# A two-layer interaction tower on one core: the first layer's product cut into four column tiles, its exp and its sum moved ahead

## The chip, the cores and the metric

The kernel runs on one core of a Trainium2 chip. The time is that of the device in microseconds (us), from one launch of the whole program; a median over three runs is given. The engines are named as the profile names them: PE (TensorE's matmuls), PEld (its weight loads, which overlap the matmuls), DVE (VectorE), ACT (ScalarE), POOL (GpSimd) and SP (SyncE, which here issues DMAs).

## What is computed

For 512 examples, 40 embedding rows of 32 numbers are gathered. Two layers follow, the first with `res = inputs` of 40 fields, the second with the first one's output of 200; a small tower of matmuls ends it.

```
for wq, wk, wv, cw in params:                          # two layers
    phi = einsum('bfk,bgk->bkfg', inputs * wk, res * wq)
    alpha = softmax(phi, axis=2)                       # over f, the 40 fields
    x = alpha * transpose(inputs * wv, (0, 2, 1))[:, :, :, None]
    out = einsum('bkc,cj->bjk', x.reshape(B, K, -1), cw[0])   # c = 40 x 40, then 40 x 200; j = 200
    outs.append(out); res = out
z = concatenate(outs, 1).sum(-1)
h = relu(concatenate([z, dense_ctx], 1) @ W_top1 + b_top1)
y = relu(h @ W_top2 + b_top2) @ W_top3
```

## The kernel before

**Turns.** Four examples (a quad) times 32 channels fill the 128 partitions, so there are 128 quads, and one turn of the program takes one quad through each stage. The stages are spread over several turns: while quad t is in its second layer, quad t+2 has its first layer's product made, quad t+3 its first layer's softmax, quad t+4 its first layer's scores, and quads t-1 and t-2 are being summed. Each engine has its own program, written out by hand in one order, and the engines meet at semaphores only. Most turns run in seven loops whose body is two turns (`LOOPS`: turns 2 to 22, 22 to 34, 34 to 54, 54 to 66, 66 to 86, 86 to 98, 98 to 124); a few turns at either end are written out. From turn 34 on a turn also holds a step of the second layer's contraction (`turn_step`, `contract`, lines L838 and L886).

**First layer of a quad.** POOL makes the scores in `x0` (L423, 128x1600), DVE shifts them (`shift0`, L593), ACT takes their exp in place (`exp_0`, L725), DVE sums over the fields and inverts (`sum_0`, L510; `rec_0`, L517), POOL scales twice (`scale_x0`, L413 and L416), PE transposes 13 pieces of up to 124 columns into the PSUM tile `pF` (`turn_x0`, L825), ACT copies them to `x0T` (L668, L672), and PE multiplies them by the weights `cw0_sb` in 13 matmuls that add up into `pO`, 128 partitions by 200 (`out0_of`, L898, seven of them in group 0 and six in group 1).

**Second layer of a quad.** It goes through five rounds r of eight fields. PE makes the scores of a round in `pF` (`phi_of`, L873), ACT takes their exp (`exp_1`, L685), and the next round's scores wait until that exp has read `pF`. PE adds the exps over the fields (`sums_of`, L854), DVE inverts the sum (`rec_1`, L524), PE spreads it (`spread_rec`, L909), DVE multiplies the four examples' exps by it (`norm`, L539, b = 0 to 3), and PE forms the weighted sums of an example as soon as it is multiplied (`xsum_of`, L921 and L926). POOL adds the exps of rounds 0 and 1 (`add_pair`, L408), which spares PE some sums.

**Tiles of the array.** An fp32 matmul stands in the trace as two matmul and two weight-load records. The products of L873 and L909 use four row tiles (32 rows each), those of L854, L921 and L926 four column tiles (32 columns each, written to 32 partitions of PSUM); those of L898, L886, L815 and L825 use the whole array.

**Order on the engines.** In a turn PE does: z0 of t+1, the transposes of t+2, the step's transposes, the last weighted sum of t-2, the last sums of t-1, scores of round 0, the step's contraction, the spreading, round 1, L898 group 0, round 2, L898 group 1, round 3, and then sums and rounds by turns. ACT does: the copies of `x0T`, the exp of round 0, `exp_0`, `keep_xsum` (L714), the exp of round 1, and so on. DVE does: `rec_1`, `norm` 0 and 1, `sum_0`, `rec_0`, small work, `norm` 2 and 3, `shift0`.

Of the kernel before, what the change touches and what calls it, by code (L numbers as in the profile page):

```python
# [12 lines left out]
B, F, K, G = 512, 40, 32, 200  # L13
NB = P // K
# [5 lines left out]
NCH = -(-C0 // ROWS0)  # L20
# [14 lines left out]
def counts(n):  # L35

    return not isinstance(n, int) or n > 0


def live(t):  # L40

    return not isinstance(t, int) or 0 <= t < QUADS


def last_quad(t):
    return isinstance(t, int) and t == QUADS - 1


def step_of(t):

    return not isinstance(t, int) or 0 <= t - LAG < XB * (CHUNKS - 1)
# [29 lines left out]
def cin_tower(nc, ids, tables, dense, wa, wq1, wd, cw0, cw1, w1, b1, w2, b2, w3, consts, x_scratch, out):  # L81
    with ExitStack() as ctx:
        def sb(name, shape, dt=F32):
            return ctx.enter_context(nc.sbuf_tensor(name, shape, dt))

        def psum(name, shape):
            return ctx.enter_context(nc.psum_tensor(name, shape, F32))
# [44 lines left out]
        x0T = sb("x0T", [P, NCH, P])  # L132
        cw0_sb = sb("cw0_sb", [P, NCH, G])
# [27 lines left out]
        n = 2 * G  # L161
# [11 lines left out]
        pO = psum("pO", [P, 512])  # L173
# [307 lines left out]
        def _(dve):  # L481
# [24 lines left out]
            def sum_0(t, u):  # L506
                dve.wait_ge(s["exp0_made"], t + 1)
                if counts(t):
                    dve.wait_ge(s["rec0_made"], t)
                dve.tensor_reduce(sum0[:], x0[:, u, :].rearrange("p (g f) -> p g f", f=F), AX_X, ALU.add  # L510
                                  ).then_inc(s["sum0_made"], 1)

            def rec_0(t):
                dve.wait_ge(s["sum0_made"], t + 1)
                if counts(t):
                    dve.wait_ge(s["x0_scaled"], t)
                dve.reciprocal(rec0[:], sum0[:]).then_inc(s["rec0_made"], 1)  # L517

            def rec_1(t):
                dve.wait_ge(s["sums_made"], t + 1)  # L520
                if counts(t):
                    dve.wait_ge(s["rec_spread"], t)
                    dve.wait_ge(s["rec_stored"], t * 16)
                dve.reciprocal(rec1[:], pS).then_inc(s["rec_made"], 1)  # L524

            def add_z1(t, chunk):
                q = t - LAG
                dve.wait_ge(s["step_made"], q + 1)
                dve.wait_ge(s["z1_added"], q + 1)
                dve.tensor_tensor(z1[:, chunk, :], z1[:, chunk, :], pZ1, ALU.add).then_inc(s["z1_added"], 1)  # L530

            def norm(t, u, b):
                if b < 2:
                    dve.wait_ge(s["rec_spread"], t + 1)
                elif last_quad(t):
                    dve.wait_ge(s["rec_spread"], QUADS + 1)
                else:
                    dve.wait_ge(s["rec_copied"], t * 2 + b - 1)
                dve.tensor_tensor(ex[:, u, b, :, :], ex[:, u, b, :, :],  # L539
                                  pR[:, b % 2, 0:KH * G].unsqueeze(1).to_broadcast([P, Q, KH * G]),  # L540
                                  ALU.mult).then_inc(s["mult_made"], 1)
# [27 lines left out]
            def ends0(t, u):  # L569
                dve.wait_ge(s["abc_made"], t + 1)  # L570
                if counts(t):
                    dve.wait_ge(s["guard_step"], t * 4)
                a = abc[:, u, 0, :]
                dve.tensor_reduce(ends[:, 0:1], a, AX_X, ALU.max).then_inc(s["guard_step"], 1)
                dve.tensor_reduce(ends[:, 1:2], a, AX_X, ALU.min).then_inc(s["guard_step"], 1)

            def low(t, u):
                dve.wait_ge(s["guard_step"], t * 4 + 2)
                dve.tensor_scalar(low0, abc[:, u, 1, :], ends[:, 1:2], None, ALU.mult).then_inc(s["guard_step"], 1)
# [16 lines left out]
            def turn(t, u, fetched, chunk):  # L596
                step = chunk is not None and step_of(t)
                if live(t - 1):
                    rec_1(t - 1)
                if step:  # L600
                    add_z1(t, chunk)
                if live(t - 1):
                    norm(t - 1, 1 - u, 0)
                    norm(t - 1, 1 - u, 1)
                if live(t + 3):
                    sum_0(t + 3, 1 - u)
                    rec_0(t + 3)
                if live(t + 4):
                    ends0(t + 4, u)
                if live(t + 1):  # L610
                    max_a(t + 1, 1 - u)
                    make_w(t + 1, 1 - u)
                filling = isinstance(t, int) and t < 0
                if live(t + 2) and not filling:
                    make_c(t + 2)
                if live(t - 1):
                    norm(t - 1, 1 - u, 2)
                    norm(t - 1, 1 - u, 3)
                if live(t + 4):
                    low(t + 4, u)  # L620
                    guard0(t + 4, u)
                    shift0(t + 4, u)
                if live(t + 2) and filling:
                    make_c(t + 2)
# [20 lines left out]
        def _(act):  # L645
# [28 lines left out]
            def keep_step(t):  # L674
                q = t - LAG
                act.wait_ge(s["step_turned"], q + 1)
                if counts(q):
                    act.wait_ge(s["step_made"], q)
                nc.scalar.copy(xqT[:], pF[0:DEEP, 3, P:3 * P]).then_inc(s["step_kept"], 1)
# [43 lines left out]
            def exp_0(t, u):  # L723
                act.wait_ge(s["phi0_shifted"], t + 1)
                nc.scalar.activation(x0[:, u, :], x0[:, u, :], ACT.Exp).then_inc(s["exp0_made"], 1)  # L725
# [8 lines left out]
            def turn(t, u, fetched, chunk):  # L734
                step = chunk is not None and step_of(t)
                filling = isinstance(t, int) and t < 0
                if filling and live(t + 3):
                    exp_0(t + 3, 1 - u)
                if live(t + 1):
                    keep_z0(t + 1)  # L740
                if live(t + 2):
                    keep_x0T(t + 2, step)
                if step:
                    keep_step(t)
                for r in range(Q):
                    if live(t):
                        exp_1(t, u, r)
                    if r == 0 and live(t + 3) and not filling:
                        exp_0(t + 3, 1 - u)
                    if r == 0 and live(t - 2):  # L750
                        keep_xsum(t - 2)
                        if isinstance(t, int) and t >= QUADS:
                            move_rows(t - 2)
                    if r in (2, 3) and live(t - 1) and not last_quad(t - 1):
                        copy_rec(t - 1, r - 2)
                    if r == 2 and live(t + 1):
                        split_c(t + 1, 1 - u)
                if live(t + 2):
                    keep_out0(t + 2)
                if fetched is not None:  # L760
                    major_some(u, *fetched)
# [4 lines left out]
            n = F // EKF0  # L766
# [33 lines left out]
        def _(pe):  # L800
# [88 lines left out]
            def out0_of(t, g, step):  # L889
                pe.wait_ge(s["x0T_kept"], t + 1)  # L890
                if g == 0:
                    if counts(t):
                        pe.wait_ge(s["z0_kept"], t)
                    if step:
                        pe.wait_ge(s["z1_added"], t - 2 - LAG + 2)
                for ch in GROUPS[g]:
                    n = min(ROWS0, C0 - ch * ROWS0)
                    ins = pe.matmul(pO[:, 0:G], x0T[0:n, ch, :], cw0_sb[0:n, ch, :],  # L898
                                    start=(ch == 0), stop=(ch == NCH - 1))
                if g == 1:  # L900
                    ins.then_inc(s["out0_made"], 1)

# [118 lines left out]
            for c in range(CHUNKS):  # L1021
                ins = pe.transpose(pSX[0:NDENSE, c * P:(c + 1) * P], dense_sb[:, c, :], ident)
# [9 lines left out]
            for h in range(2):  # L1032
                if h:
                    pe.wait_ge(s["z1_kept"], 1)
                for c in range(CHUNKS - 1):
                    ins = pe.transpose(pSX[0:H, c * P:(c + 1) * P], z1[:, c, h * H:(h + 1) * H], ident)
# [35 lines left out]
            for h in range(2):  # L1072
                ins = pe.transpose(pSX[0:H, h * P:(h + 1) * P], z1[:, CHUNKS - 1, h * H:(h + 1) * H], ident)
# [4 lines left out]
            for r in range(N1 // P):  # L1078
                pe.wait_ge(s["h1_kept_dve" if r % 2 else "h1_kept"], r // 2 + 1)
                for c in range(N2 // P):  # L1080
                    ins = pe.matmul(pR[:, c, :], w2_sb[:, r, c * P:(c + 1) * P], h1T[:, r, :],
                                    start=(r == 0), stop=(r == N1 // P - 1))
                    if r == N1 // P - 1:
                        ins.then_inc(s["h2_made"], 1)
            for r in range(N2 // P):
                pe.wait_ge(s["h2_kept_dve" if r else "h2_kept"], 1)
                ins = pe.matmul(pSX[0:1, :], w3_sb[:, r:r + 1], h2T[:, r, :], start=(r == 0), stop=(r == 1))
# [56 lines left out]
```

## Time and profile before

| what | value |
|---|---|
| median of 3 runs | 2735.87 us (2735.61 to 2737.35) |
| the profiled execution's own time | 2739.15 us |
| its span, first to last instruction | 2737.3 us |
| mean granted clock of TensorE | 0.986 of 2.4 GHz |
| busy PE, DVE, POOL, ACT | 94%, 80%, 75%, 61% of the span |
| chain that ended last | 89% PE |
| L898's share of that chain | 21% |

The span lies 1.85 us under the profiled execution's own time. The busy shares say which engine works most, the chain says whose work had to end before the last instruction could; a share in the chain counts waiting for nobody, so it is time that the end feels.

### The profile page before, as it was taken

The numbers are of one execution on the slowest core, as the hardware profiler recorded it, in microseconds if no ns is written. First come the engines' busy times: TensorE is split into PE (matmuls) and PEld (weight loads), VectorE is DVE, ScalarE is ACT, GpSimd is POOL, SyncE is SP. The second block draws the span as 40 slices with busy tenths as digits, with TensorE's granted clock in tenths as the row PEclk, the third lists the DMA queues.
The fourth block names the chain that finished last, engine by engine and source line by source line (L and its number), as shares of the span: only waits on it lengthen the run. The fifth ranks groups of instructions, "written<-read, shape, count | busy, mean of one in ns | idle before, by whom it ended". The sixth has DMA issues, their size and how long they took to land.

```text
span 2737.3 us, 103244 instructions
## 1 busy us (share of the span) xinstructions
PE 2573.4 (94%) x42248; PEld 2053.0 (75%) x42248; DVE 2189.8 (80%) x2178; ACT 1678.2 (61%) x2240; POOL 2041.7 (75%) x1220
## 2 busy tenths in 40 slices
PE   0659999999999999999999999999999999999989
PEld 0547777777777878878888888778788888888866
DVE  1458888878888888888888888878888888888852
ACT  1436666666666666666666666666666666666641
POOL 6757888867778888877778888877777777777730
PEclk9889999999999999999999999999999999999989
DMA  3142222222222222232222222223222222222243
GB/s 94 29 129 53 58 54 58 54 72 55 57 63 72 73 70 76 69 87 73 70 72 73 72 73 72 68 63 96 69 73 69 74 66 75 66 76 66 76 119 93
DMA packets 204747, 196.78 MB, mean 72 GB/s; under 512 B 52746, under 2 KB 201706, under 8 KB 204667
## 3 DMA queue, kind: packets, MB, share of 16 engines
q1 hardware_dynamic: 197114, 186.38, 25.3%
q0 software_dynamic: 7168, 9.03, 1.8%
q8 instruction: 55, 0.90, 0.1%
q10 hardware_dynamic: 384, 0.26, 0.1%
q14 instruction: 26, 0.21, 0.0%
HBM read 141.22 MB, written 61.77 MB: 74 GB/s over the span
## 4 chain that ended last, share of the span: by engine, by line
PE 89%; POOL 3%; DVE 2%; DMA 2%; issue 1%; SPq 1%; ACT 1%; ACTq 0%; DVEq 0%; POOLq 0%
PE pO L898 21%; PE pF L873 19%; PE pSX L854 13%; PE pSX L921 13%; PE pF L825 7%; PE pR L909 4%; PE pSX L926 3%; PE pO L886 3%; PE pO L815 2%; DVE rec L524 2%; POOL ex L371 1%; PE pF L838 1%; PE pO L1061 1%; POOL x L416 1%; POOL x L413 1%
## 5 line engine op out<-in xcount | busy, mean ns | idle before, releaser
L685 ACT ACTIVATE ex<-pF 128x1600 f32<-128x1600 f32 x640 | 965.4, 1508 | 704.5 <-PE pF L873 704.5
L539 DVE TENSOR_TENSOR ex<-ex,pR 128x2000 f32<-128x2000 f32 x512 | 1121.5, 2231 | 115.1 <-PE pR L909 86.5
L408 POOL TENSOR_TENSOR pair<-ex 128x1600 f32<-128x1600 f32 x128 | 459.9, 3593 | 306.9 <-ACT ex L685 306.9
L873 PE MATMUL pF<-xphi,wphi 32*128 32x200 f32 x10240 | 617.3, 355 | 36.3 <-ACT ex L685 35.3
L898 PE MATMUL pO<-cw_sb,x0T 124*128 124x200 f32 (+1 forms) x3328 | 635.0, 342 | 1.3 <-ACT x0T L672 1.3
L898 PEld LDWEIGHTS pO<-cw_sb,x0T 124*128 124x128 f32 (+1 forms) x3328 | 556.6, 191 | 62.4 <-issue 60.3
L873 PEld LDWEIGHTS pF<-xphi,wphi 32*128 32x128 f32 x10240 | 418.9, 185 | 176.2 <-issue 102.0
L423 POOL TENSOR_TENSOR x<-abc 128x1600 f32<-128x1600 f32 x128 | 368.6, 2880 | 173.9 <-PE pF L825 173.8
L416 POOL TENSOR_TENSOR x<-x,abc 128x1600 f32<-128x1600 f32 x128 | 464.2, 3626 | 10.0
L921 PE MATMUL pSX<-ex,vsel 128*32 128x200 f32 x8192 | 447.7, 337 | 0.0
L524 DVE RECIPROCAL rec<-pSX 128x200 f32<-128x200 f32 x128 | 180.2, 1408 | 244.8 <-PE pSX L854 244.8
L413 POOL TENSOR_TENSOR x<-x,rec 128x1600 f32<-128x1600 f32 x128 | 369.0, 2883 | 9.4 <-DVE rec L517 2.4
L854 PE MATMUL pSX<-ex,sel 128*32 128x200 f32 x6144 | 339.7, 339 | 0.0
L921 PEld LDWEIGHTS pSX<-ex,vsel 128*32 128x32 f32 x8192 | 243.6, 111 | 81.0 <-issue 7.7
L593 DVE TENSOR_TENSOR x<-x,pR 128x1600 f32<-128x1600 f32 x128 | 233.0, 1821 | 13.5 <-POOL x L423 9.0
L510 DVE TENSOR_REDUCE sum<-x 128x40 f32<-128x1600 f32 x128 | 231.9, 1812 | 14.7 <-ACT x L725 14.7
L825 PE MATMUL pF<-cst,x 128*124 128x128 f32 (+1 forms) x1664 | 212.6, 280 | 25.6 <-POOL x L416 25.6
L854 PEld LDWEIGHTS pSX<-ex,sel 128*32 128x32 f32 x6144 | 163.4, 110 | 93.0 <-issue 61.9
L668 ACT COPY x0T<-pF 124x512 f32<-124x512 f32 x384 | 201.1, 594 | 43.4 <-PE pF L825 43.3
L563 DVE SCALAR_TENSOR_TENSOR wphi<-a_s,a_max,pR 128x640 f32<-128x640 f32 x256 | 214.1, 878 | 16.4 <-DVE a_max L553 0.2
L926 PEld LDWEIGHTS pSX<-ex,vsel 128*32 128x32 f32 x8192 | 179.7, 111 | 41.5
L825 PEld LDWEIGHTS pF<-cst,x 128*124 128x124 f32 (+1 forms) x1664 | 190.3, 145 | 26.2 <-issue 21.5
(102 smaller groups left out, 2346.6 us busy)
## 6 DMA issues: line engine op xcount, KB each, us to landing
rec_bc<-r_rows SPq DMA_DIRECT2D x254, 200.0 KB
c_rows<-c SPq DMA_DIRECT2D x256, 100.0 KB
u<-c_rows SPq DMA_DIRECT2D x128, 200.0 KB, 2.4
cwq<-cw_b SPq DMA_DIRECT2D x96, 195.3 KB
x_scratch<-xsum SPq DMA_DIRECT2D x126, 125.0 KB, 3.5
xq<-x_scratch SPq DMA_DIRECT2D x96, 125.0 KB
r_rows<-rec SPq DMA_DIRECT2D x127, 50.0 KB, 1.9
e_rows<-ekf SPq DMA_DIRECT2D x8, 640.0 KB, 3.9
```

The source lines that it names most:

```text
L408: pool.tensor_tensor(pair[:], ex[:, u, :, 0, :], ex[:, u, :, 1, :], ALU.add).then_inc(s["pair_made"], 1)
L413: pool.tensor_tensor(v, v, rec0[:].unsqueeze(2).to_broadcast([P, F, F]), ALU.mult).then_inc(s["x0_scaled"], 1)
L416: pool.tensor_tensor(v, v, abc[:, u, 2, :].unsqueeze(1).to_broadcast([P, F, F]), ALU.mult).then_inc(s["x0_made"], 1)
L423: pool.tensor_tensor(x0[:, u, :].rearrange("p (g f) -> p g f", f=F), abc[:, u, 1, :].unsqueeze(2).to_broadcast([P, F, F]), abc[:, u, 0, :] ...
L539: dve.tensor_tensor(ex[:, u, b, :, :], ex[:, u, b, :, :], pR[:, b % 2, 0:KH * G].unsqueeze(1).to_broadcast([P, Q, KH * G]), ALU.mult).then ...
L685: nc.scalar.activation(ex[:, u, :, r, :], pF[:, :, 0:KH * G], ACT.Exp).then_inc(s["exp_made"], 1)
L825: ins = pe.transpose(pF[0:n, ch // 4, (ch % 4) * P:(ch % 4 + 1) * P], x0[:, u, ch * ROWS0:ch * ROWS0 + n], ident)
L854: ins = pe.matmul(pS[K * b:K * b + K, :], sel[:, h, :], src, start=(r == 2 and h == 0), stop=(r == Q - 1 and h == KH - 1), skip_group_chec ...
L873: ins = pe.matmul(pF[:, b, h * G:(h + 1) * G], wphi[K * b:K * b + K, u, n:n + P], xphi[K * b:K * b + K, u, h * G:(h + 1) * G], start=True, ...
L898: ins = pe.matmul(pO[:, 0:G], x0T[0:n, ch, :], cw0_sb[0:n, ch, :], start=(ch == 0), stop=(ch == NCH - 1))
L921: pe.matmul(pX[K * c:K * c + K, 0:G], w[:, h * Q + c, :], ex[:, u, b, c, h * G:(h + 1) * G], start=False, stop=False, skip_group_check=True)
L926: ins = pe.matmul(pX[K * c:K * c + K, G:G + part], w[:, h * Q + Q - 1, :], ex[:, u, b, Q - 1, g0:g0 + part], start=False, stop=(b == NB - ...
```

## The change

Three edits:

- `out0_of`: each of the 13 matmuls becomes four, one for each block of 32 columns of `x0T`, written to 32 partitions of `pO` each. The weights that stream past (`cw0_sb`, 200 columns) are the same for the four.
- ACT: `exp_0` of quad t+3 stands ahead of the exp of round 0 instead of behind it.
- DVE: `sum_0` and `rec_0` of quad t+3 stand between `norm` 0 and `norm` 1 instead of behind `norm` 1.

```
--- before.py
+++ after.py
@@ -601,10 +601,11 @@
                     add_z1(t, chunk)
                 if live(t - 1):
                     norm(t - 1, 1 - u, 0)
-                    norm(t - 1, 1 - u, 1)
                 if live(t + 3):
                     sum_0(t + 3, 1 - u)
                     rec_0(t + 3)
+                if live(t - 1):
+                    norm(t - 1, 1 - u, 1)
                 if live(t + 4):
                     ends0(t + 4, u)
                 if live(t + 1):
@@ -742,11 +743,11 @@
                     keep_x0T(t + 2, step)
                 if step:
                     keep_step(t)
+                if live(t + 3) and not filling:
+                    exp_0(t + 3, 1 - u)
                 for r in range(Q):
                     if live(t):
                         exp_1(t, u, r)
-                    if r == 0 and live(t + 3) and not filling:
-                        exp_0(t + 3, 1 - u)
                     if r == 0 and live(t - 2):
                         keep_xsum(t - 2)
                         if isinstance(t, int) and t >= QUADS:
@@ -895,8 +896,10 @@
                         pe.wait_ge(s["z1_added"], t - 2 - LAG + 2)
                 for ch in GROUPS[g]:
                     n = min(ROWS0, C0 - ch * ROWS0)
-                    ins = pe.matmul(pO[:, 0:G], x0T[0:n, ch, :], cw0_sb[0:n, ch, :],
-                                    start=(ch == 0), stop=(ch == NCH - 1))
+                    for b in range(NB):
+                        cols = slice(K * b, K * b + K)
+                        ins = pe.matmul(pO[cols, 0:G], x0T[0:n, ch, cols], cw0_sb[0:n, ch, :],
+                                        start=(ch == 0), stop=(ch == NCH - 1), skip_group_check=True)
                 if g == 1:
                     ins.then_inc(s["out0_made"], 1)
```

PE's program, in the steady loops: the stretch between the scores of round 1 and those of round 3 of a turn (L873 before is L874 in the changed kernel, L898 is L901). Before:

```order
L869 ISA
L873 MATMUL pF<-xphi,wphi 128x200 x8
L895 REGISTER_ALU
L898 MATMUL pO<-cw_sb,x0T 128x200 x7
L869 REGISTER_ALU
L873 MATMUL pF<-xphi,wphi 128x200 x8
L898 MATMUL pO<-cw_sb,x0T 128x200 x6
```

And of the change:

```order
L870 ISA
L874 MATMUL pF<-xphi,wphi 128x200 x8
L896 REGISTER_ALU
L901 MATMUL pO<-cw_sb,x0T 32x200 x28
L870 REGISTER_ALU
L874 MATMUL pF<-xphi,wphi 128x200 x8
L901 MATMUL pO<-cw_sb,x0T 32x200 x24
```

The place of the two groups is the same; 13 matmuls of 128 output partitions have become 52 of 32.

ACT's program, a turn with a step, from the last copies of the transposes to the exp of round 1 (L685 before is L686 in the changed kernel, L725 is L726). Before:

```order
L672 COPY x0T<-pF 112x128
L679 COPY xqT<-pF 125x256
L682 REGISTER_ALU
L685 ACTIVATE ex<-pF 128x4x400
L724 REGISTER_ALU
L725 ACTIVATE x<-x 128x1600
L714 COPY xsum<-pSX 128x250
L682 REGISTER_ALU
L685 ACTIVATE ex<-pF 128x4x400
```

And of the change:

```order
L673 COPY x0T<-pF 112x128
L680 COPY xqT<-pF 125x256
L725 REGISTER_ALU
L726 ACTIVATE x<-x 128x1600
L683 REGISTER_ALU
L686 ACTIVATE ex<-pF 128x4x400
L715 COPY xsum<-pSX 128x250
L683 REGISTER_ALU
L686 ACTIVATE ex<-pF 128x4x400
```

The exp of the first layer has moved up by one exp; what follows the exp of round 0 is now the copy of `xsum`.

DVE's program, a turn without a step, from the second layer's reciprocal on. Before:

```order
L524 RECIPROCAL rec<-pSX 128x200
L539 TENSOR_TENSOR ex<-ex,pR 128x2000 x2
L510 TENSOR_REDUCE sum<-x 128x40
L517 RECIPROCAL rec<-sum 128x40
L570 REGISTER_ALU
```

And of the change:

```order
L524 RECIPROCAL rec<-pSX 128x200
L539 TENSOR_TENSOR ex<-ex,pR 128x2000
L510 TENSOR_REDUCE sum<-x 128x40
L517 RECIPROCAL rec<-sum 128x40
L539 TENSOR_TENSOR ex<-ex,pR 128x2000
```

One of the two products now follows the sum and the reciprocal of the first layer.

## Rows read from the trace of the kernel before

**Rows 1.** The page: busy time of each engine, share of the span, instructions.
```profile
PE 2573.4 (94%) x42248; PEld 2053.0 (75%) x42248; DVE 2189.8 (80%) x2178; ACT 1678.2 (61%) x2240; POOL 2041.7 (75%) x1220
```

**Rows 2.** Seven loops: us, busy of PE, PEld, DVE, ACT, POOL, clock, DMA, GB/s.
```profile
561.00:799.00 238.00, 225.96 (x3862) 179.82 (x3866) 199.66 (x192) 153.16 (x193) 174.61 (x96) 0.99 0.22 60
800.00:1192.00 392.00, 392.00 (x6558) 314.58 (x6561) 340.58 (x339) 261.61 (x359) 330.18 (x200) 1.00 0.28 73
2071.00:2581.00 510.00, 510.00 (x8542) 409.34 (x8538) 443.22 (x443) 333.06 (x441) 379.43 (x209) 1.00 0.27 71
```

**Rows 3.** The chain that ended last, 1260 to 1282 us: start, length, what.
```profile
1261.15 0.89 PE pF L873 x16
1263.79 0.83 PE pF L873 x16
1264.63 2.56 PE pO L898 x14
1267.19 0.89 PE pF L873 x16
1268.08 2.23 PE pO L898 x12
1270.31 0.89 PE pF L873 x16
1271.20 0.82 PE pSX L854 x16
1272.02 0.68 PE pSX L921 x16
...
1274.61 1.49 PE pSX L854 x32
1276.10 0.68 PE pSX L921 x16
1276.78 0.18 PE pSX L926 x16
...
1280.76 0.89 PE pF L873 x16
```

**Rows 4.** Timeline 1400 to 1424 us, in step turns: start, length, engine, line, instruction.
```profile
1414.72 1.45 PEld L825 LDWEIGHTS pF<-cst,x 128*124 128x124 f32 x13
1414.80 1.61 PE L825 MATMUL pF<-cst,x 128*124 128x128 f32 x13
1415.05 1.82 DVE L593 TENSOR_TENSOR x<-x,pR 128x1600 f32<-128x1600 f32 x1
...
1417.07 0.41 ACT L679 COPY xqT<-pF 125x256 f32<-125x256 f32 x1
1418.23 0.96 PE L873 MATMUL pF<-xphi,wphi 32*128 32x200 f32 x16
1419.26 1.50 ACT L685 ACTIVATE ex<-pF 128x1600 f32<-128x1600 f32 x1 [1.78 <-PE pF L873]
1420.66 1.53 ACT L725 ACTIVATE x<-x 128x1600 f32<-128x1600 f32 x1
...
1422.09 0.36 ACT L714 COPY xsum<-pSX 128x250 f32<-128x250 f32 x1
1422.33 1.52 ACT L685 ACTIVATE ex<-pF 128x1600 f32<-128x1600 f32 x1
1423.93 3.59 POOL L408 TENSOR_TENSOR pair<-ex 128x1600 f32<-128x1600 f32 x1 [3.42 <-ACT ex L685]
```

**Rows 5.** The same view, the turn before: DVE, POOL, ACT and PE.
```profile
1401.32 4.38 DVE L539 TENSOR_TENSOR ex<-ex,pR 128x2000 f32<-128x2000 f32 x2 [0.54 <-PE pR L909]
1405.62 1.81 DVE L510 TENSOR_REDUCE sum<-x 128x40 f32<-128x1600 f32 x1
1407.47 0.40 DVE L517 RECIPROCAL rec<-sum 128x40 f32<-128x40 f32 x1
1407.95 2.88 POOL L413 TENSOR_TENSOR x<-x,rec 128x1600 f32<-128x1600 f32 x1
...
1410.21 0.50 ACT L699 COPY pR<-rec_bc 128x400 f32<-128x400 f32 x1
1410.23 0.86 PE L921 MATMUL pSX<-ex,vsel 128*32 128x200 f32 x16
1410.92 3.63 POOL L416 TENSOR_TENSOR x<-x,abc 128x1600 f32<-128x1600 f32 x1
```

**Rows 6.** The same view, 700 to 720.5 us, a turn without a step.
```profile
703.20 1.82 DVE L593 TENSOR_TENSOR x<-x,pR 128x1600 f32<-128x1600 f32 x1
705.06 0.29 ACT L672 COPY x0T<-pF 112x128 f32<-112x128 f32 x1
707.19 1.50 ACT L685 ACTIVATE ex<-pF 128x1600 f32<-128x1600 f32 x1 [1.84 <-PE pF L873]
707.86 0.94 PE L909 MATMUL pR<-rec,spread 32*128 32x200 f32 x8 [0.73 <-DVE rec L524]
```

**Rows 7.** DMA queues: whole page, then 560:605, 799:839, 560:2071 us (packets, MB, share).
```profile
q8 instruction: 55, 0.90, 0.1%
q8 instruction: 6, 0.10, 1.0%
q8 instruction: 5, 0.08, 0.9%
q8 instruction: 27, 0.44, 0.1%
```

**Rows 8.** The page: DMA issues with KB each and us to landing.
```profile
r_rows<-rec SPq DMA_DIRECT2D x127, 50.0 KB, 1.9
```

More of the change, by code:

```diff
@@ L603, in turn @@
                     norm(t - 1, 1 - u, 0)
-                    norm(t - 1, 1 - u, 1)
                 if live(t + 3):
@@ L607, in turn @@
                     rec_0(t + 3)
+                if live(t - 1):
+                    norm(t - 1, 1 - u, 1)
                 if live(t + 4):
@@ L744, in turn @@
                     keep_step(t)
+                if live(t + 3) and not filling:
+                    exp_0(t + 3, 1 - u)
                 for r in range(Q):
@@ L747, in turn @@
                         exp_1(t, u, r)
-                    if r == 0 and live(t + 3) and not filling:
-                        exp_0(t + 3, 1 - u)
                     if r == 0 and live(t - 2):
@@ L897, in out0_of @@
                     n = min(ROWS0, C0 - ch * ROWS0)
-                    ins = pe.matmul(pO[:, 0:G], x0T[0:n, ch, :], cw0_sb[0:n, ch, :],
-                                    start=(ch == 0), stop=(ch == NCH - 1))
+                    for b in range(NB):
+                        cols = slice(K * b, K * b + K)
+                        ins = pe.matmul(pO[cols, 0:G], x0T[0:n, ch, cols], cw0_sb[0:n, ch, :],
+                                        start=(ch == 0), stop=(ch == NCH - 1), skip_group_check=True)
                 if g == 1:
```

## The prediction

> **What bounds the kernel now.** I read the page first, then the table of stretches, then the chain of work that ended last, and last the instructions of one turn in order of time. The page has TensorE busy for 94% of the span, the other engines for at most 80% [rows 1]. In the table of stretches the reader is to see that the rest of that 94% lies at the ends: in the loop of turns 34 to 54 TensorE is busy for all 392.00 us, in the last loop for all 510.00 us, both at a granted clock of 1.00, its upper level of 2.4 GHz [rows 2]. Only in the loops without a step (turns 22 to 34 here) is it free for 5%. In the chain, one turn with a step goes from 1261.15 to 1280.76 us, 19.61 us, and all its pieces are PE's: nobody else is waited for for longer than a change of tiles takes [rows 3]. So in about 124 of the 128 turns (those at the start wait for loads) a us that PE is spared in a turn is a us less per turn, as long as nothing else ends as late as PE.
>
> **Edit 1, four column tiles.** The chain prices both forms [rows 3]. On the whole array 14 records of L898 take 2.56 us and 12 take 2.23 us: (2.56 - 2.23) / 2 = 0.165 us each, and 2.56 - 14 x 0.165 = 0.25 us once a group. In four column tiles 16 records take 0.82 us when they come after the row tiles of L873 (L854), and 0.68 us when they follow other column tiles (L921): 0.68 / 16 = 0.0425 us each, and 0.82 - 0.68 = 0.14 us once a group. L854 x32 gives the same, 1.49 = 0.81 + 0.68. These have the shape of the new matmuls (128 rows by 32 columns, 200 moving columns; the new ones 124 rows), so I take them whole. Group 0 becomes 56 records, 56 x 0.0425 + 0.14 = 2.52 us against 2.56; group 1 48 records, 48 x 0.0425 + 0.14 = 2.18 us against 2.23. Four tiles that stream together cost per chunk just what the whole array costs; the gain is in the start of a group, where 32 columns of weights are loaded ahead of the first matmul and not 128. From the sums of the groups that is 0.04 + 0.05 = 0.09 us a turn, from the difference of the once-a-group costs alone 2 x 0.11 = 0.22 us. I take 0.13, nearer the sums, since they hold the whole of a group. 124 turns x 0.13 us = 16.1 us. The ends are 0.09 (11 us) and 0.22 (27 us).
>
> Nothing else of L898 moves: same weights, same place, same semaphore. The 78 further instructions of each kind a turn (39 matmuls, two records each) must be handed to PE in time. The rows show 32 column-tile records in 1.49 us and 16 more in the next 0.68 us, each with its weight load [rows 3], and the new groups need no faster supply.
>
> The Trainium skill (TensorE: Matmul & The Clock Gate, section "Wait — 56ns, not 53.3ns?") speaks against this: with one way of decoding, the sequencer spends about 62 ns per matmul, which binds when the array work per matmul is shorter. By it, 104 records x 62 ns = 6.4 us against today's 4.79, so an estimated 1.66 us a turn lost, 206 us in all. The trace does not agree: 42.5 ns a record for runs of 32 and more.
>
> **Edit 2, the exp of the first layer goes ahead.** It takes 1.53 us on ACT [rows 4]. ACT stands idle for 1.78 us ahead of the exp of round 0, since that waits for the scores (L873) [rows 4], and for 1.84 us in turns without a step [rows 6]. Its input, L593, is done at 1415.05 + 1.82 = 1416.87 us, ACT's last copy at 1417.07 + 0.41 = 1417.48, so the exp runs from there to about 1419.01, and the exp of round 0 starts at 1419.26 as now: 0.25 us of slack. Without a step: L593 done at 705.02, copies at 705.35, the exp done at 706.88, needed at 707.19: 0.31 us. The cost is nothing, and the cover is this idle time; without it (the exp late by d) round 0's exp, PE's round 1 and with it the turn would be late by d. What it gives: the exp of round 1 stood behind it and `xsum`, at 1422.33 [rows 4]; the scores of round 1 are ready 2.58 us after those of round 0 by the chain, at about 1421.8, so it starts some 0.5 us earlier. So does POOL's pair (L408), which waits for that exp with 3.42 us idle, and what POOL does after it.
>
> **Edit 3, the sum ahead of the second product.** `sum_0` and `rec_0` are 1.81 + 0.40 us [rows 5]. The reciprocal now ends 2.2 us earlier, at about 1405.7 instead of 1407.87. POOL's scaling started at 1407.95, right behind pair and reciprocal [rows 5]; now both are earlier and it starts with pair's end, 0.5 us sooner. The second product ends 2.2 us later, at about 1407.9; its readers are L921 of example 1, at 1410.23, and the copy into the second PSUM slot at 1410.21 [rows 5], so 2.3 us are left. DVE's total ahead of products 2 and 3 is unchanged. On their own the two moves give nothing, since no piece of the chain is theirs. They cover edit 1: POOL ends the scaling at 1414.55 and PE's transposes start at 1414.72 [rows 4, 5], 0.17 us, which a PE that comes 0.13 us earlier would nearly use up. With the moves about 0.5 us are left. The next to be late would be DVE's reciprocal in turns without a step, for which PE already waits (0.73 us idle ahead of L909 [rows 6]); that wait starts and ends with PE's own sums and doesn't grow.
>
> **The sum.** The profiled execution took 2739.15 us, 1.85 us over its span and 3.3 us over the median. Its own time becomes 2739.15 - 16.1 = 2723.0; the median 2735.87 - 16.1 = 2719.8 us, 0.6% less.
>
> **The rivals.**
>
> *The longer loop body no longer stays in the instruction buffer (slower).* The trace shows PE's instructions come in packets of about 16 KB: 27 (0.44 MB) from 560 to 2071 us, for five loop bodies [rows 7]. A body is two turns; in the loop of turns 34 to 54, 6558 matmul and 6561 weight-load records in 392 us [rows 2], at 39.3 us a pass, make 1315 records, with registers and waits about 1360 instructions: some 250 a packet. The packets come in the first pass alone: 6 in the first pass of one loop, 5 in that of the next, and the first passes of the five loops have 6, 5, 5, 6 and 5, all of the 27 (two shown) [rows 7]. So a body that touches seven packets (six, and the one it began in) is kept, and the next is fetched ahead. The change adds 78 x 4 = 312 instructions, 1670 in all: 6.5 packets, which touch seven or eight. Counting the instructions ahead of each loop (624 are added before the first), I get eight for three loops (turns 34 to 54, 54 to 66, 86 to 98), with 9 + 5 + 5 = 19 jumps back; 28 if my offset is off by ten. No run shows whether eight are kept. If not, every such jump waits for a packet. Such a packet takes 1.2 us (1.0% of 16 engines over 45 us for 6 [rows 7]); PE has at most the body's last two groups in hand by then, 0.68 + 0.18 us [rows 3]. Bounds: 1.2 - 0.9 = 0.3 us, and 1.9 us (issue to landing of a small DMA [rows 8]) + 1.2 = 3.1 us; I take 2 us, nearer the landing. 19 x 2 = 38 us, less 16: +22, 2758 us. From 19 x 0.3 (2725) to 28 x 3.1 (2807). It decides against the change from 16.1 / 19 = 0.85 us a jump on. For it: the size; against it: seven are kept, and nothing shows a limit.
>
> The Trainium skill (Runtime: NRT & Kernel Launch, section "Instruction fetch mechanics") gives TensorE 2048 instructions in blocks of 256, eight blocks, and says that a taken branch out of the window stalls. The block size agrees with rows 7; the limit is not shown by any run here. By it eight and one ahead don't fit; that is why this rival stands close behind the forecast.
>
> *The exp is late (slower).* If `exp_0` started only with the scores' end, 1.53 - 0.25 = 1.28 us a turn, 159 us more. It needs L593 0.6 us later than now; DVE's work ahead of it is unchanged.
>
> *PE's gain goes into another wait (same).* If the transposes waited for POOL as before, 0 to 0.13 us a turn would stay. The rows give POOL 0.5 us, so little for it.
>
> *Column tiles fed too slowly (slower),* 2.84 us for group 0 if every 16 records took 0.81: 124 x 0.5 = 62 us more. The 0.68 rows speak against it.
>
> **How the numbers follow.** Forecast 0.45 (2709 to 2725 by the ends of edit 1); instruction buffer 0.40, of which 0.32 slower, 0.06 within 0.2%, 0.02 faster; lost in another wait 0.07; exp late 0.04; slow feed 0.04. About 0.2% (5.5 us) is what a measurement of this kernel can tell from no change. Faster 0.45 (0.43 of the forecast and 0.02), slower 0.32 + 0.04 + 0.04 = 0.40, same 0.15. The likeliest time is the forecast's, 2719.8 us. The range must take in the buffer's middle: from 2709 to 2765 leaves out its upper part (0.10) and most of the two small slow cases (0.07).
>
> **What would show it.** Right: two pieces of about 2.50 and 2.17 us for the product in the chain, turns of 19.5 us with a step, `exp_0` ended before the scores of round 0, POOL's scaling right behind pair, no wait of the transposes; about 67 packets of instructions (12 more, 3100 instructions). Wrong by the buffer: 67 and some 20 to 40 more, arriving in every pass of three loops, and a hole in PE of 1 to 3 us every second turn there. Wrong by the exp: the exp of round 0 no longer right behind its scores.

## The result, and the profile after

The changed kernel takes 2775.41 us (median of 4 runs, 2774.57 to 2776.26), the kernel before in the same runs 2736.14 us. The ratio is 1.0143, 95% interval 1.0125 to 1.0161: 39 us slower. The forecast was 2719.8 us, 16 us faster, and the time lies above the whole stated range (2709 to 2765), within what the first rival of the prediction could cost (2725 to 2807). The profiled execution took 2774.57 us, its span is 2772.7 us.

First the part that came as forecast. The chain that ended last, in a turn of the loop of turns 34 to 54 (start, length, what; times in us; L901 is L898 of before, L874 is L873):

```profile
1000.22 0.90 PE pF L874 x16
1001.12 2.50 PE pO L901 x56
1003.62 0.89 PE pF L874 x16
1004.51 2.17 PE pO L901 x48
```

These answer to [rows 3]: the two groups of the product went from 2.56 and 2.23 us to 2.50 and 2.17, 0.12 us less a turn. From one turn's first matmul to the next one's, the median in the last loop fell from 19.644 to 19.523 us, as much.

Four of the loops with steps, as in [rows 2]; the columns are us, busy of PE, PEld, DVE, ACT and POOL, granted clock, DMA share, GB/s:

```profile
798.00:1188.00 390.00, 390.00 (x8138) 292.06 (x8132) 341.01 (x341) 263.35 (x357) 330.43 (x201) 1.00 0.27 73
1189.00:1455.00 266.00, 244.38 (x4858) 181.58 (x4862) 203.68 (x205) 158.25 (x204) 174.40 (x96) 0.96 0.24 70
1848.00:2113.00 265.00, 244.73 (x4878) 182.20 (x4874) 203.96 (x205) 158.98 (x206) 174.50 (x96) 0.96 0.25 71
2114.00:2621.00 507.00, 507.00 (x10574) 379.72 (x10570) 443.43 (x443) 336.21 (x441) 379.51 (x208) 1.00 0.25 71
```

The loop of turns 34 to 54 is 2 us shorter and the last one 3 us. But the loops of turns 54 to 66 and of turns 86 to 98 (second and third row), some 240 us long before, take 266 and 265 us, PE idles for 20 to 22 us in each, and the mean granted clock falls to 0.96. All of the loss lies in these two; the turns of the other loops are shorter than before. The chain inside one of them, over a jump from the loop's end to its start:

```profile
1277.36 0.68 PE pSX L924 x16
1278.04 0.18 PE pSX L929 x16
1278.21 3.72 issue
1281.93 0.51 PE pO L816 x4
1282.44 1.85 PE pF L826 x13
1284.29 0.43 PE pF L839 x2
1284.72 1.49 PE pSX L924 x16
1286.21 0.33 PE pSX L929 x16
1286.54 0.87 PE pSX L855 x16
```

PE waits 3.72 us for nothing that the profile shows, and then works slowly: the 16 records of L924 take 1.49 us instead of 0.81 in a pass of a spared loop, the 13 transposes of L826 1.85 instead of 1.47. The granted clock around it, in stretches (columns as above):

```profile
1272.00:1278.00 6.00, 6.00 (x170) 4.51 (x164) 5.87 (x6) 3.62 (x4) 5.84 (x3) 1.00 0.33 95
1278.00:1281.90 3.90, 0.21 (x20) 0.07 (x8) 2.69 (x4) 0.00 (x0) 0.50 (x2) 1.00 0.25 66
1281.90:1286.30 4.40, 4.37 (x51) 3.60 (x55) 0.00 (x0) 3.37 (x7) 1.85 (x1) 0.67 0.01 4
1286.30:1290.00 3.70, 3.70 (x56) 2.46 (x48) 1.77 (x2) 1.98 (x3) 2.07 (x3) 0.93 0.02 4
1290.00:1316.00 26.00, 26.00 (x549) 19.15 (x547) 23.38 (x21) 16.76 (x22) 18.52 (x10) 1.00 0.27 79
```

After the idle stretch the mean clock is 0.67: for part of it TensorE is at its lower level, 1.2 GHz. So this jump costs the hole, 3.72 us, and some 1.7 us of half clock (0.07 + 0.38 + 0.21 + 0.68 + 0.15 + 0.19 us, what the six groups behind the hole take over their usual lengths), 5.4 us together. The ten holes of the two loops are 36.2 us (the waits of the change, below), 3.6 us in the mean; with the 1.7 that is 5.3 us a jump. What PE waits for stands in the DMA queues: the packets of instructions in the whole page, in one pass of this loop, in this loop (1233 to 1455 us), and in the whole loop of turns 34 to 54 (packets, MB, share):

```profile
q8 instruction: 157, 2.57, 0.4%
q8 instruction: 9, 0.15, 1.5%
q8 instruction: 45, 0.74, 1.5%
q8 instruction: 7, 0.11, 0.1%
```

Before there were 55, one for each block of the program [rows 7]. The program has grown by 12, to 67. The other 90 are nine for each of ten passes: after the first pass of these two loops (six passes each) every pass brings its eight blocks, and one more, again. In the other loops they come once.

### The profile page after: what moved, and what is told of

Read it like the earlier page. It is cut to its first block, busy times and chain, and to the rows that moved or that the text cites. A ratio compares the mean times of both kernels' runs of the same rounds, so it can differ in the third digit from the quotient of the medians.

```text
span 2772.7 us, 123212 instructions
## 1 busy us (share of the span) xinstructions
PE 2571.6 (93%) x52232; PEld 1913.0 (69%) x52232; DVE 2190.0 (79%) x2178; ACT 1694.0 (61%) x2240; POOL 2041.3 (74%) x1220
## 4 chain that ended last, share of the span: by engine, by line
PE 87%; POOL 3%; issue 3%; DVE 2%; DMA 2%; SPq 1%; ACT 1%; DVEq 0%; ACTq 0%; POOLq 0%
PE pO L901 20%; PE pF L874 19%; PE pSX L855 13%; PE pSX L924 13%; PE pF L826 7%; PE pR L912 4%; PE pSX L929 3%; PE pO L887 3%; PE pO L816 2%; DVE rec L524 2%; POOL ex L371 1%; PE pF L839 1%; PE pO L1064 1%; POOL x L416 1%; ACT ex L686 1%
## 5 line engine op out<-in xcount | busy, mean ns | idle before, releaser
L686 ACT ACTIVATE ex<-pF 128x1600 f32<-128x1600 f32 x640 | 964.0, 1506 | 690.6 <-PE pF L874 690.6
L408 POOL TENSOR_TENSOR pair<-ex 128x1600 f32<-128x1600 f32 x128 | 465.9, 3640 | 257.4 <-ACT ex L686 257.3
L874 PE MATMUL pF<-xphi,wphi 32*128 32x200 f32 x10240 | 617.8, 355 | 37.4 <-ACT ex L686 36.5
L901 PE MATMUL pO<-cw_sb,x0T 124*32 124x200 f32 x13312 | 618.1, 335 | 1.3 <-ACT x0T L673 1.3
L874 PEld LDWEIGHTS pF<-xphi,wphi 32*128 32x128 f32 x10240 | 419.4, 185 | 197.5 <-issue 122.2
L901 PEld LDWEIGHTS pO<-cw_sb,x0T 124*32 124x32 f32 x13312 | 407.2, 110 | 174.6 <-issue 60.3
L924 PE MATMUL pSX<-ex,vsel 128*32 128x200 f32 x8192 | 453.5, 340 | 1.0 <-issue 1.0
L924 PEld LDWEIGHTS pSX<-ex,vsel 128*32 128x32 f32 x8192 | 245.2, 111 | 85.1 <-issue 11.1
L826 PE MATMUL pF<-cst,x 128*124 128x128 f32 (+1 forms) x1664 | 218.4, 285 | 27.1 <-POOL x L416 27.1
L826 PEld LDWEIGHTS pF<-cst,x 128*124 128x124 f32 (+1 forms) x1664 | 195.1, 148 | 27.7 <-issue 21.6
```

The costliest lines, as they stand in the source:

```text
L408: pool.tensor_tensor(pair[:], ex[:, u, :, 0, :], ex[:, u, :, 1, :], ALU.add).then_inc(s["pair_made"], 1)
L686: nc.scalar.activation(ex[:, u, :, r, :], pF[:, :, 0:KH * G], ACT.Exp).then_inc(s["exp_made"], 1)
L826: ins = pe.transpose(pF[0:n, ch // 4, (ch % 4) * P:(ch % 4 + 1) * P], x0[:, u, ch * ROWS0:ch * ROWS0 + n], ident)
L874: ins = pe.matmul(pF[:, b, h * G:(h + 1) * G], wphi[K * b:K * b + K, u, n:n + P], xphi[K * b:K * b + K, u, h * G:(h + 1) * G], start=True, ...
L901: ins = pe.matmul(pO[cols, 0:G], x0T[0:n, ch, cols], cw0_sb[0:n, ch, :], start=(ch == 0), stop=(ch == NCH - 1), skip_group_check=True)
L924: pe.matmul(pX[K * c:K * c + K, 0:G], w[:, h * Q + c, :], ex[:, u, b, c, h * G:(h + 1) * G], start=False, stop=False, skip_group_check=True)
```

## The experiments

**The theory** (first rival of the prediction): PE's loop body has grown from 1359 to 1671 instructions (1328 to 1640 without a step); where it touches eight blocks of 256, the start is gone from the instruction buffer at the jump back, and the body is fetched again. **Rivals**: (1) the moved exp and sum make the loss; (2) column tiles are fed too slowly, or these two loops are slow by what their turns do.

**One part alone.** e1 has edits 2 and 3 without edit 1, e2 edit 1 without the others.

```
-                    ins = pe.matmul(pO[:, 0:G], x0T[0:n, ch, :], cw0_sb[0:n, ch, :],
-                                    start=(ch == 0), stop=(ch == NCH - 1))
+                    for b in range(NB):                       # this in e2, not in e1
+                        cols = slice(K * b, K * b + K)
+                        ins = pe.matmul(pO[cols, 0:G], x0T[0:n, ch, cols], cw0_sb[0:n, ch, :], ...)
```

> Edits 2 and 3 alone: the exp and the sum of the first layer are moved, the product stays on the whole array, so PE's loop bodies are as long as before (1328 and 1359 instructions). Theory (a body that touches eight blocks of 256 instructions is fetched again at every jump): 55 instruction packets as before, no hole in PE at the jumps, 2736 us, within 5 us of the kernel before. Rival 1 (the moves make the loss): 2775 us and holes behind the exp of round 0. In both, POOL's pair starts about 0.5 us earlier than before.

Measured: 2737.72 us, ratio 1.0004 (0.9994 to 1.0013), 55 packets.

> Edit 1 alone: 52 matmuls in column tiles, the exp and the sum where they were before. Theory: the same 157 packets as the whole change, a 3.7 us hole and a fall of the granted clock at each of ten jumps, 2775 us if the moves give nothing; up to 2786 if PE's transposes now wait for POOL by up to 0.1 us a turn. Rival 1 (the moves make the loss): 2721 us.

Measured: 2781.03 us, ratio 1.0161 (1.0144 to 1.0178), 157 packets. Rival 1 falls: the moves alone change nothing, the column tiles alone bring the whole loss. The waits of PE in e2 and in the change, at the start of a turn (engine, line, waited for: us in all, times, longest); in e2:

```profile
PE pO L815 <- issue: 37.3, 10, 4.3
```

and in the change:

```profile
PE pO L816 <- issue: 36.2, 10, 4.1
```

Ten holes in each, one for each jump back in the two loops.

**The same loops, shifted.** Nothing inside a loop is changed; small matmuls ahead of the first loop move all of them along in their blocks. The program's instructions ahead of a loop, counted in blocks of 256, say which loops touch eight.

```
+            def fill(n):
+                for i in range(n):
+                    c = K * (i % NB)
+                    pe.matmul(pSX[c:c + K, 500:504], sel[:, 0, :], ident[:, 0:4], start=True, stop=True,
+                              skip_group_check=True)
...
+            fill(18)                                          # e9: fill(60)
             run_turns(pe, turn, prepare, drain=drain)
```

> The changed kernel with 18 small matmuls (72 instructions, their result not used) ahead of PE's first loop, so that every loop starts 72 instructions later in its block; nothing in any loop differs. Theory: other loops touch eight blocks: turns 22 to 34, 54 to 66 and 98 to 124 instead of 54 to 66 and 86 to 98, so 5 + 5 + 12 = 22 jumps are paid instead of 10; 67 + 22 x 9 = 265 packets; 12 more jumps x 5.4 us = 65 us more than the change, 2840 us. Rival 2 (column tiles are fed too slowly, or these two loops are slow for a reason of their own turns): 2776 us, 157 packets, the same two loops.

Measured: 2860.33 us, ratio 1.045 (1.0429 to 1.0471). The packets, of e3:

```profile
q8 instruction: 265, 4.34, 0.7%
```

and its holes, ahead of the first matmul of a turn and ahead of the transposes:

```profile
PE pO L816 <- issue: 82.5, 22, 4.4
PE pF L832 <- issue: 6.5, 7, 1.7
```

Both counts are those expected, 265 packets and 22 jumps. The turns say where: 22 to 34, 54 to 66 and 98 to 124 became slow, and the loop of turns 86 to 98 is back at a median of 19.524 us a turn. Rival 2 falls, since no loop's work has changed. The time is 20 us over the expected 2840: over e4's 2720.15 us below, which has no jump, a jump cost 6.4 us here, not 5.4. The first holes are 3.75 us in the mean; 0.3 us a jump are second holes, which the change does not have, and what is left, some 2.3 us against 1.7, is slower work behind the holes (the mean granted clock of the run is 0.969, that of the change 0.981).

> The changed kernel with 60 small matmuls (240 instructions, result not used) ahead of PE's first loop, which moves every loop back by 16 instructions in its block. The loop of turns 34 to 54, which begins within some ten instructions of a block's edge in the changed kernel and was not refetched, then has 14 to 26 instructions in its first block and touches eight for certain. Theory: three loops refetch (34 to 54, 54 to 66, 86 to 98), 9 + 5 + 5 = 19 jumps, 67 + 1 + 19 x 9 = 239 packets, 2720 + 19 x 5.5 to 6.5 us = 2825 to 2844. Rival (that loop was spared because its last block is entered a hundred instructions ahead of the jump, not because it touches seven): the same two loops, 157 or 158 packets, 2776 us.

Measured: 2853.14 us, ratio 1.0423 (1.0373 to 1.0474). Of e9, packets:

```profile
q8 instruction: 239, 3.92, 0.6%
```

and holes at two places of a turn, ahead of the first matmul and ahead of the transposes:

```profile
PE pO L816 <- issue: 66.9, 19, 4.3
PE pF L832 <- issue: 24.1, 9, 3.5
```

239 packets and 19 holes, as expected: the loop of turns 34 to 54 was spared in the changed kernel because it begins at a block's edge and touches seven. Its nine jumps are the dearest here (turns 34 to 54 take 468.8 us against 394.6, 8.2 us a jump). The nine holes of the second kind are theirs: by the count, only 14 to 26 instructions lie in the first block, which fits PE soon waiting for the second one too. The sum went 9 us over the range; the second holes alone are 24.1 us.

**The length without the column tiles.** e6 is the kernel before with 39 of those small matmuls at the end of each of PE's turns that makes a product, so that every loop body has as many instructions as in the changed kernel. They write to the bank in which the second layer's weighted sums add up and disturb these, so its output is not the reference's.

```
                 if live(t - 1):
                     xsum_of(t - 1, 1 - u, 2)
+                if live(t + 2):
+                    fill(39)
```

> The kernel before, product on the whole array and both orders as before, with 39 small matmuls a turn (four moving columns, result not used) at the end of PE's turn, so that its program has instruction for instruction the length of the changed one. The small matmuls cost time of their own in every turn (some 0.3 to 1 us), which the loops that keep their body show. Theory (length alone does it): 157 packets, the loops of turns 54 to 66 and 86 to 98 alone refetch, each of their ten jumps 5 to 6 us dearer than a pass of the other loops. Rival 2 (the column tiles' own supply): 67 packets, all loops with steps alike.

Measured: 2896.35 us. The small matmuls cost 0.8 us a turn everywhere (medians of 20.33 to 20.45 us in the loops with steps that are kept), and the same two loops as in the changed kernel are slow beyond that, at medians of 22.78 and 22.80. So the length alone, without a column tile in the product, brings the refetch. Its packets:

```profile
q8 instruction: 148, 2.42, 0.4%
```

That is 67 + 9 x 9, nine jumps and not ten. These nine cost some 7 us each over a pass of the kept loops, more than the 5 to 6 expected, with holes of 4.7 to 5.2 us. One jump, the first of the loop of turns 54 to 66, was free; in order of time (start, length, engine, line, instruction):

```profile
1281.32 0.69 PE L822 MATMUL pSX<-cst,sel 128*32 128x4 f32 x60
1282.16 0.32 PE L822 MATMUL pSX<-cst,sel 128*32 128x4 f32 x18 [0.16 <-issue]
1282.71 0.51 PE L815 MATMUL pO<-cst,out 128*100 128x4 f32 x4 [0.23 <-issue]
```

The jump lies between L822 and L815, with 0.23 us of idle, the usual change of tiles. In that first pass only six packets arrived, where the other first passes of eight-block bodies had seven: the packet after the body's last block had not been asked for yet. In the next pass no instruction packet arrives at all from 1283 to 1323 us, and the jump at its end is dear again. This suggests that eight blocks do fit and that it is the ninth, fetched ahead, that takes the first one's place. One pass shows it, and no run here set it up on purpose.

**No jump at all.** In e4 the changed kernel's turns on PE are all written out, in e5 those of the kernel before.

```
-        if unrolled and fetched is not None:
+        if unrolled == "all" or unrolled and fetched is not None:
             for t in range(first, end):
-                turn(t, t % 2, (fetched, (t - first) // 2), chunk)
+                turn(t, t % 2, fetched and (fetched, (t - first) // 2), chunk)
...
-            run_turns(pe, turn, prepare, drain=drain)
+            run_turns(pe, turn, prepare, "all", drain=drain)
```

> The changed kernel with all of PE's turns written out, no loop on PE and so no jump back; the other engines keep their loops. PE's program is 105 thousand instructions, 411 blocks of 256. Theory: about 411 packets, in an even stream, no hole of 3.7 us, turns of 19.31 us without a step and 19.52 with one throughout, 2721 us, below both kernels. Rival 2 (the column tiles are fed too slowly) or a fetch that can't keep up with a straight program: holes at block ends, over 2736 us.

Measured: 2720.15 us, ratio 0.9937 (0.9921 to 0.9954), faster than both kernels. Its packets and its product in the chain:

```profile
q8 instruction: 411, 6.73, 1.0%
```

```profile
1257.86 2.51 PE pO L901 x56
1260.37 0.89 PE pF L874 x16
1261.26 2.17 PE pO L901 x48
```

411 packets cost nothing that shows when they are asked for in order: 6.73 MB of code stream in under the work, and the turns have the 19.52 us of the spared loops.

> The kernel before with all of PE's turns written out and nothing else changed. Theory: its bodies were kept in the buffer anyway, so writing them out gives nothing: 2736 us, within 5 us of the kernel before, turns of 19.43 and 19.64 us. Rival (the 16 us of the changed kernel written out come from the loops' register and branch instructions): about 2720 us.

Measured: 2732.44 us, ratio 0.9984 (0.9975 to 0.9994). The expected "within 5 us" holds, but the interval leaves out 1: writing out gives the kernel before some 4 us. Its turns are as long as in the loops; what the 4 us are is not settled. One place is seen in the profiled executions: PE waits for ACT ahead of turn 86 in both kernels, 2.7 us before and 2.5 in e5, and over the 4 us behind it the mean granted clock is 0.50 before and 1.00 in e5, so that the turn takes 22.88 us there and 19.68 here. One execution of each doesn't show that it is always so. By this run about 12 of e4's 16 us come from the change itself.

**Shorter bodies.** e7 uses two column tiles of 64, e8 four of 32 in group 0 alone; both keep the loops and the moves.

```
-                    for b in range(NB):
-                        cols = slice(K * b, K * b + K)
+                    for b in range(2):                        # e7
+                        cols = slice(2 * K * b, 2 * K * b + 2 * K)
...
+                    for b in range(1 if g else NB):           # e8
+                        cols = slice(0, P) if g else slice(K * b, K * b + K)
```

> The changed kernel with two column tiles of 64 instead of four of 32: bodies of 1432 and 1463 instructions, which touch six or seven blocks. Theory: 59 packets, no hole at the jumps; the weights of 64 columns ahead of a group's first matmul take a time between those of 32 and 128, so about half of the gain, 2728 us (2721 to 2736).

Measured: 2722.14 us, ratio 0.995 (0.9933 to 0.9966), 59 packets. Of e7, the chain:

```profile
1257.91 2.52 PE pO L901 x28
1260.43 0.89 PE pF L874 x16
1261.32 2.18 PE pO L901 x24
```

and its packets:

```profile
q8 instruction: 59, 0.97, 0.1%
```

Two tiles give 0.09 of the 0.12 us a turn, more than the half expected, with half as many instructions as four (26 matmuls a quad), and no loop is refetched. It is the version to keep: as fast as e4 within what the runs can tell, with the short program.

> The changed kernel with four column tiles in group 0 of the product alone, group 1 on the whole array: bodies of 1496 and 1527 instructions, seven blocks at most. Theory: 61 or 62 packets, no hole at the jumps, half of the gain, 0.06 us a turn, 2728 us. Rival 2 (column tiles fed too slowly): above 2736.

Measured: 2726.89 us, ratio 0.997 (0.9956 to 0.9984), 61 packets and 0.06 us less a turn, as expected; the column tiles are fed fast enough here too.

## Why the prediction was wrong

**The step that failed** is the choice between the forecast and the first rival. The forecast took the longer body for one that stays in the buffer ("a body that touches seven packets [...] is kept"; eight: "no run shows"), with 0.45 against 0.40, so its sum has no term for the jumps. e3 and e9 show that eight are not kept, by count: 22 and 19 jumps, 265 and 239 packets. The Trainium skill (Runtime: NRT & Kernel Launch, section "Instruction fetch mechanics") gives TensorE room for 2048 instructions, eight blocks of 256; these runs agree, in that seven blocks and one ahead are kept and eight and one ahead are not. The same section speaks of a window of two blocks for a taken branch; the runs differ, as the loop of turns 34 to 54 of the changed kernel, which touches seven, makes its nine jumps with 7 packets in all. The prediction weighed "nothing shows a limit" too highly: a body of 6.5 blocks that had been one of 5.3 is a step towards any limit, and the trace before could not speak of it.

**What PE spares: right.** 0.13 us a turn was the term, 0.12 was measured. With the fetch out of the way (e4) the time is 2720.15 us; that it meets the forecast's 2719.8 is in part luck, since some 4 us of it come from writing out (e5). Four tiles stream as fast as the array: a chunk more or less is 0.33 us in both (2.50 - 2.17 after, 2.56 - 2.23 before). The start of a group is shorter, by 0.06 us and not by the 0.11 of the prediction's upper end.

**The price of a jump: too small.** The rival had 2 us, within 0.3 and 3.1; about 5.3 were measured, above the upper bound. The hole itself is 3.6 us in the mean, where the upper bound of one landing and one packet was 3.1. In the hole at 1278.21 the one packet took some 1.7 us (2.8% of 16 engines from 1278.3 to 1282 us); what fills the rest no run shows. And a term for the clock was missing, the 1.7 us of slow work behind the hole. [rows 2] show loops at 0.99 and 1.00 alone, but the trace of before held the sign: PE waits for ACT at the start of three loops (waited for: us in all, times, longest), and after one of these waits a stretch of 4 us is at a mean clock of 0.60 (columns as in [rows 2]), after the other two at 0.63 and 0.50.

```profile
PE pO L815 <- ACT e_f L654: 8.1, 3, 2.7
1196.70:1200.70 4.00, 4.00 (x27) 3.54 (x31) 0.00 (x0) 2.46 (x6) 1.42 (x3) 0.60 0.00 0
```

Such a fall does not follow every time: after two of e4's three waits of 2.5 us there, and after one hole of 3.6 us in e9, the next 4 us are at 1.00.

**The number of jumps: 19 forecast, 10 paid.** The loop of turns 34 to 54 did not refetch: by e9, where a shift by 16 instructions makes it pay, it begins close to a block's edge, which the count of the instructions ahead of it missed. The two errors partly cancel, by luck: 19 x 2 = 38 us were counted for the rival and 10 x 5.3 = 53 paid. 53 less the 15 gained (124 x 0.12) is 38, close to the 39 measured.

**The moves: right, and small.** In the changed kernel, turns of the loop 34 to 54 (start, length, engine, line, instruction):

```profile
1015.89 0.41 ACT L680 COPY xqT<-pF 125x256 f32<-125x256 f32 x1
1016.15 1.58 ACT L726 ACTIVATE x<-x 128x1600 f32<-128x1600 f32 x1
1018.09 1.50 ACT L686 ACTIVATE ex<-pF 128x1600 f32<-128x1600 f32 x1 [0.35 <-PE pF L874]
...
1022.25 3.65 POOL L408 TENSOR_TENSOR pair<-ex 128x1600 f32<-128x1600 f32 x1 [0.65 <-ACT ex L686]
...
1023.82 0.40 DVE L517 RECIPROCAL rec<-sum 128x40 f32<-128x40 f32 x1
...
1025.85 2.89 POOL L413 TENSOR_TENSOR x<-x,rec 128x1600 f32<-128x1600 f32 x1
...
1028.82 3.63 POOL L416 TENSOR_TENSOR x<-x,abc 128x1600 f32<-128x1600 f32 x1
...
1033.03 1.46 PEld L826 LDWEIGHTS pF<-cst,x 128*124 128x124 f32 x13
```

The exp of the first layer (L726) has filled ACT's idle time of [rows 4], with 0.35 us left ahead of the exp of round 0, which still starts right behind its scores; the reciprocal is done 1.6 us ahead of POOL's scaling, which now starts right behind pair; POOL ends at 1032.45 us and the transposes start at 1033.03, 0.58 us later, where there were 0.17 [rows 4, 5]. Without the moves (e2) the turns of the last loop are 19.564 us, with them 19.523: 0.04 us a turn. That this is the use of the cover fits e2's trace, where POOL ends at 2510.68 us and the transposes start 0.12 us later, as close as before. Alone (e1) the moves give nothing.

**Slow feeding of column tiles: did not occur.** The rule of some 62 ns per matmul, weighed in the prediction (the Trainium skill, TensorE: Matmul & The Clock Gate, section "Wait — 56ns, not 53.3ns?"), would have shown in e4 and e8. The trace of e4 does not agree with it: 56 records in 2.51 us are 45 ns each, the start of the group included.

## What to carry to other kernels

An edit that multiplies instructions has a price beside its engine time: count the blocks of 256 instructions that the loop body touches, with one more fetched ahead. Here seven stayed over the jump back and eight did not. Keep the body below that, or write the loop out. The count of instruction packets in the profile tells at once: here more packets than the program has blocks meant that something was fetched again. Where the gain is in the start of a group, half the split can give most of it, as e7's two tiles did.

## What the runs showed of the hardware

- A loop body of TensorE that touches eight blocks of 256 instructions is fetched again in whole in each pass, nine packets a pass (157, 265 and 239 packets in the change, e3 and e9; the one free jump of e6 apart). The hole is 2.9 to 4.4 us in these runs and 4.7 to 5.2 in e6; a second one of up to 3.5 us follows in e9, where the first block holds few instructions, and of up to 1.7 us in e3.
- Straight code cost nothing that shows to fetch: 411 packets in e4, 39 of them from 1430 to 1670 us, with TensorE busy for all 240.00 us.
- In the change, a hole of 3.7 us was followed by 4.4 us at a mean granted clock of 0.67; the hole's length alone is two thirds of the cost of a jump.
- Two column tiles of 64 stream 200 columns at the pace of four of 32: 2.52 against 2.51 us for the seven chunks of group 0.
